# Linear attention in a four-layer kernel: key feature innermost, and query work kept in PSUM

### What does this kernel compute?

```python
q, k, v = (qkv[:, :nH], qkv[:, nH:2 * nH], qkv[:, 2 * nH:])
q = jax.nn.softmax(q, axis=-1) * Hs ** (-0.5)
k_exp = jnp.exp(k - jnp.max(k, axis=2, keepdims=True))
k_exp_cumsum = jnp.cumsum(k_exp, axis=2)
kv_outer = jnp.einsum('bhtc,bhtd->bhtcd', k_exp, v)
kv_cumsum = jnp.cumsum(kv_outer, axis=2)
kv = kv_cumsum / (k_exp_cumsum[..., None] + 1e-09)
xo = jnp.einsum('bhtc,bhtcd->bhtd', q, kv)
...
return xo @ W_out.T
```

### What was edited?

The outer products, and with them the sums and products, are laid out with the key feature innermost, so that the sum over keys reads neighbouring elements. VectorE does that sum for all 36 groups. The copy of the queries out of PSUM goes away: `query_shift` reads bank 5. From the third tile on, key sums at the queries, denominators and logarithms stand in bank 7. The variance goes to bank 5, so that the centred values can stay in bank 4, where `normalise` reads them. In foreign tiles `sum_upto` is split: one place is added after the second group, the last one behind the fourth multiplication; the scan of the key sums and the normalisation come behind the fourth sum over keys.

```diff
+        def var_bank(t):
+            return 5 if 0 < t < NF - 1 else post_bank(t)
+        def sums_bank(t):
+            return 7 if t > NO else 5
+        def centred(t):
+            return yc if var_bank(t) == post_bank(t) else bank[:, post_bank(t), :]
...
-                ko = room_of(kexp, t)[:, at].rearrange("p (h c o) -> p h c o", c=HS, o=1)
-                vo = room_of(val, t)[:, at].rearrange("p (h o d) -> p h o d", o=1, d=HS)
-                return pl.tensor_tensor(to.rearrange("p (h c d) -> p h c d", c=HS, d=HS),
+                ko = room_of(kexp, t)[:, at].rearrange("p (h o c) -> p h o c", c=HS, o=1)
+                vo = room_of(val, t)[:, at].rearrange("p (h d o) -> p h d o", o=1, d=HS)
+                return pl.tensor_tensor(to.rearrange("p (h d c) -> p h d c", c=HS, d=HS),
...
-            def evac_queries(t):
-                act.wait_ge(s("q_ps"), t + 1)
-                ge(act, s("qsh_done"), t)
-                a.activation(qtok, bank[:, 5, :], ACT.Copy).then_inc(s("qtok_done"), 1)
...
-                a.activation(lz, eq, ACT.Ln, scale=float(HS) ** 0.5).then_inc(s("lz_done"), 1)
+                den = bank[:, 7, :] if t > NO else eq
+                a.activation(den if t > NO else lz, den, ACT.Ln, scale=float(HS) ** 0.5).then_inc(s("lz_done"), 1)
...
             def queries(t):
+                if t > NO:
+                    pe.wait_ge(s("lnv_done"), t - 2)
...
             def turn_sums(t):
...
+                if t > NO:
+                    pe.wait_ge(s("st_done"), kept_before[-1])
+                    pe.wait_ge(s("qd_done"), t)
...
-                    t_ = tp(bank[:, 5, c * P:(c + 1) * P], at_queries, ident)
+                    t_ = tp(bank[:, sums_bank(t), c * P:(c + 1) * P], at_queries, ident)
...
             def group_out(g):
...
-                for i in range(HS):
-                    t_ = mm(to, prod[g % 2][:, i * P:(i + 1) * P], ident, start=(window == 0 and i == 0), stop=(i == HS - 1))
+                t_ = mm(to, xo[g % 2], ident, start=False, stop=True) if window else tp(to, xo[g % 2], ident)
...
             def variance(t):
...
-                mm(bank[:, post_bank(t), :], jmat, sq, start=True, stop=True).then_inc(s("var_ps"), 1)
+                if t:
+                    pe.wait_ge(s("kexp_done"), parts_before[min(t + 4, NF)])
+                mm(bank[:, var_bank(t), :], jmat, sq, start=True, stop=True).then_inc(s("var_ps"), 1)
...
-            def sum_upto(t):
...
+            def add_place(t, r):
+                acc = upto[t % 2]
+                dve.wait_ge(s("place_done"), LATE * (t - NO) + r - EARLY + 1)
+                if r < BLOCK - WANT:
+                    v_.tensor_tensor(acc, acc, single_at(r), ALU.add).then_inc(s("place_added"), 1)
+                else:
+                    dve.wait_ge(s("place_added"), t - NO + 1)
+                    v_.tensor_tensor(acc, acc, single_at(r), ALU.add).then_inc(s("upto_done"), 1)
...
-                v_.tensor_tensor(heads(qsh), heads(qtok), wide(qmax, HS), ALU.subtract).then_inc(s("qsh_done"), 1)
+                v_.tensor_tensor(heads(qsh), heads(bank[:, 5, :]), wide(qmax, HS), ALU.subtract).then_inc(s("qsh_done"), 1)
...
-                v_.tensor_tensor(lz, qsh, lz, ALU.subtract).then_inc(s("qd_done"), 1)
+                v_.tensor_tensor(lz, qsh, bank[:, 7, :] if t > NO else lz, ALU.subtract).then_inc(s("qd_done"), 1)
...
-                v_.tensor_tensor(xnorm, yc, rstd, ALU.mult).then_inc(s("xnorm_done"), 1)
+                v_.tensor_tensor(xnorm, centred(t), rstd, ALU.mult).then_inc(s("xnorm_done"), 1)
...
-                v_.tensor_reduce(heads(xo[i % 2]), prod[g % 2].rearrange("p (c h d) -> p h d c", c=HS, d=HS), AX,
+                v_.tensor_reduce(heads(xo[g % 2]), prod[g % 2].rearrange("p (h d c) -> p h d c", c=HS, d=HS), AX,
...
-                    if c == CH - 1 and t:
+                    foreign = t >= NO
+                    if c == CH - 1 and t and not foreign:
                         normalise(t - 1)
                     by_query(g)
+                    if c == CH - 1 and foreign and more:
+                        add_place(t + 1, BLOCK - WANT)
                     over_keys(g)
...
-                    if c == 2 and t + 2 < NF:
+                    if c == (CH - 1 if foreign else 2) and t + 2 < NF:
                         key_sums(batch_of(t + 2))
...
-                    if NO <= t < NF - 1 and c == 1:
-                        sum_upto(t + 1)
+                    if foreign and more and c == 1:
+                        add_place(t + 1, EARLY)
+                    if c == CH - 1 and foreign:
+                        normalise(t - 1)
```

More of the change, by code:

```diff
@@ L103, in stack_model @@
             kept_before.append(kept_before[-1] + (not last))
-    by_vector = [CH * t + c for t, c, _, _ in groups if not (t == NF - 1 or c == 2)]
     def batch_of(t):
@@ L214, in stack_model @@
         val = [cw.take(T) for _ in range(2)]
-        qtok = cw.take(TILE)
+        cw.take(TILE)
         qsh, eq, lz, qn, qT, zq = (cw.take(TILE) for _ in range(6))
@@ L732, in evac_yc @@
                 ge(act, s("xnorm_done"), t)
-                a.activation(yc, bank[:, post_bank(t), :], ACT.Copy)
+                if var_bank(t) == post_bank(t):
+                    a.activation(yc, bank[:, post_bank(t), :], ACT.Copy)
                 a.activation(sq, bank[:, post_bank(t), :], ACT.Square).then_inc(s("sq_done"), 1)
@@ L737, in scale_of @@
                 act.wait_ge(s("var_ps"), t + 1)
-                a.activation(lnv, bank[:, 4, :], ACT.Ln, bias=eps_c[:]).then_inc(s("lnv_done"), 1)
+                a.activation(lnv, bank[:, var_bank(t), :], ACT.Ln, bias=eps_c[:]).then_inc(s("lnv_done"), 1)
                 act.wait_ge(s("lnv_done"), t + 1)
@@ L760, in _ @@
             key_exp(0)
-            evac_queries(0)
             evac_values(0)
@@ L801, in _ @@
                 if t == 0:
-                    evac_queries(1)
                     key_exp(1)
@@ L832, in _ @@
                     evac_kexp(t + 2)
-                if ahead:
-                    evac_queries(t + 2)
                 if more:
@@ L1101, in turn_kexp @@
                 if t == 0:
-                    pe.wait_ge(s("qtok_done"), 1)
+                    pe.wait_ge(s("qsh_done"), 1)
                 ge(pe, s("zs_done"), t)
@@ L1119, in turn_sums @@
                     pe.wait_ge(s("zq_done"), t - NO + 1)
-                pe.wait_ge(s("qtok_done"), t + 1)
+                pe.wait_ge(s("qsh_done"), t + 1)
                 if t == 0:
@@ L1133, in turn_queries @@
                 else:
-                    pe.wait_ge(s("qtok_done"), t + 2)
+                    pe.wait_ge(s("qsh_done"), t + 2)
                 for c in range(CH):
@@ L1185, in group_out @@
                     ge(pe, s("xoT_sb"), t)
[L1186 to L1189, removed]
+                pe.wait_ge(s("xo_done"), g + 1)
                 to = bank[:, 6, c * P:(c + 1) * P]
@@ L1613, in query_shift @@
             def query_shift(t):
-                dve.wait_ge(s("qtok_done"), t + 1)
+                dve.wait_ge(s("q_ps"), t + 1)
                 ge(dve, s("eq_done"), t)
                 ge(dve, s("qd_done"), t)
-                v_.tensor_reduce(qmax, heads(qtok), AX, ALU.max).then_inc(s("qmax_done"), 1)
+                v_.tensor_reduce(qmax, heads(bank[:, 5, :]), AX, ALU.max).then_inc(s("qmax_done"), 1)
                 dve.wait_ge(s("qmax_done"), t + 1)
-                v_.tensor_tensor(heads(qsh), heads(qtok), wide(qmax, HS), ALU.subtract).then_inc(s("qsh_done"), 1)
+                v_.tensor_tensor(heads(qsh), heads(bank[:, 5, :]), wide(qmax, HS), ALU.subtract).then_inc(s("qsh_done"), 1)
             def query_sum(t):
@@ L1628, in denominator @@
                 dve.wait_ge(s("qsum_done"), t + 1)
-                v_.scalar_tensor_tensor(heads(eq), heads(bank[:, 5, :]), ATTN_EPS, wide(qsum, HS),
+                to = bank[:, 7, :] if t > NO else eq
+                v_.scalar_tensor_tensor(heads(to), heads(bank[:, sums_bank(t), :]), ATTN_EPS, wide(qsum, HS),
                                         ALU.add, ALU.mult).then_inc(s("zs_done"), 1)
@@ L1633, in query_less @@
                 dve.wait_ge(s("lz_done"), t + 1)
-                v_.tensor_tensor(lz, qsh, lz, ALU.subtract).then_inc(s("qd_done"), 1)
+                ge(dve, s("qn_done"), t)
+                v_.tensor_tensor(lz, qsh, bank[:, 7, :] if t > NO else lz, ALU.subtract).then_inc(s("qd_done"), 1)
             def normalise(t):
@@ L1645, in by_query @@
                     dve.wait_ge(s("qn_done"), t + 1)
[L1647 to L1650, removed]
+                ge(dve, s("xo_done"), g - 1)
                 n, nh = P // 2, NH // 2
@@ L1653, in by_query @@
                     dve.wait_ge(s("window_ps"), 2 * g + h + 1)
-                    to = prod[g % 2].rearrange("p (c h d) -> p h c d", h=NH, d=HS)[:, h * nh:(h + 1) * nh]
-                    sums = bank[:, h, :].rearrange("p (h c d) -> p h c d", c=HS, d=HS)
```

(22 more changed lines are left out.)

### What does the profiler show before the change?

The page is one execution under the profiler, slowest core; times in us unless marked ns, Lnnn a source line. Parts: engine busy times, 40 slices in busy tenths (PEclk is TensorE's granted clock), DMA queues, the critical chain, the costliest instruction groups (busy, mean ns, idle before and its releaser), DMA issues.

```text
span 579.4 us, 6945 instructions; the slowest of 8 cores (576.0 to 579.4 us)
## 1 busy us (share of the span) xinstructions
PE 507.1 (88%) x2178; PEld 340.7 (59%) x2178; DVE 464.5 (80%) x659; ACT 265.7 (46%) x438; POOL 351.5 (61%) x322
## 2 busy tenths in 40 slices
PE   4878789697789897989999999898899979989797
PEld 3555556364436554446776777575576646766575
DVE  0699898979999999858579868887877787888733
ACT  0352535152423353322744566453454824534886
POOL 3349959998939797820246676668585645565100
PEclk9889789798979999989999999998999998989799
DMA  8700101000100000100000000000000000000001
GB/s 234 236 9 29 36 2 38 0 34 3 37 0 1 36 1 1 38 0 0 1 2 1 2 0 2 0 1 1 2 0 1 0 2 1 2 1 1 0 0 38
DMA packets 3076, 11.45 MB, mean 20 GB/s; under 512 B 416, under 2 KB 1008, under 8 KB 2784
## 3 DMA queue, kind: packets, MB, share of 16 engines
q1 hardware_dynamic: 2448, 9.84, 5.3%
q10 hardware_dynamic: 288, 0.66, 0.4%
q0 software_dynamic: 304, 0.51, 0.3%
HBM read 10.49 MB, written 0.52 MB: 19 GB/s over the span
## 4 chain that ended last, share of the span: by engine, by line
PE 47%; DVE 30%; issue 11%; POOL 4%; ACT 4%; DMA 2%; DVEq 0%; ACTq 0%; POOLq 0%
PE bank L1310 6%; PE bank L1155 5%; PE bank L1311 5%; PE bank L1312 5%; PE bank L1167 3%; DVE work L1875 3%; DVE work L1884 3%; PE bank L1200 3%; DVE work L1634 2%; POOL h_lo L613 2%; DMA shape_c<-in_shape_c 2%; PE bank L1341 2%; PE bank L1150 2%; DVE work L1640 2%; DVE prod_b L1658 2%
## 5 line engine op out<-in xcount | busy, mean ns | idle before, releaser
L613 POOL TENSOR_TENSOR h_lo<-work,h_hi 128x512 fp32r<-128x512 f32 x81 | 105.4, 1303 | 115.4 <-ACT h_hi L862 107.1
L936 ACT ACTIVATE work<-bank,vec 128x512 f32<-128x512 f32 x81 | 55.6, 686 | 86.4 <-PE bank L1312 86.1
L1875 DVE SCALAR_TENSOR_TENSOR work<-bank,vec,work 128x512 f32<-128x512 f32 x81 | 60.8, 750 | 28.0 <-ACT work L936 18.0
L1310 PE MATMUL bank<-t_hi,w_lo 128*128 128x512 f32 x162 | 79.0, 488 | 0.6 <-ACT work L853 0.6
L515 POOL TENSOR_TENSOR x<-work 128x1024 f32<-128x1024 f32 x26 | 56.6, 2179 | 19.5 <-issue 8.6
L1311 PE MATMUL bank<-t_lo,w_hi 128*128 128x512 f32 x162 | 65.6, 405 | 0.0
L1312 PE MATMUL bank<-t_hi,w_hi 128*128 128x512 f32 x162 | 65.3, 403 | 0.0
L515 POOL TENSOR_TENSOR work<-work 128x1024 f32<-128x1024 f32 x23 | 51.7, 2267 | 17.7 <-ACT work L692 11.4
L862 ACT ACTIVATE h_hi<-work 128x512 fp32r<-128x512 f32 x81 | 50.6, 625 | 23.3 <-DVE work L1884 13.8
L1884 DVE TENSOR_TENSOR work<-work,bank 128x512 f32<-128x512 f32 x72 | 49.5, 687 | 14.2 <-PE bank L1341 10.5
L1167 PE MATMUL bank<-work,shape_c 128*128 128x512 f32 x60 | 34.5, 705 | 20.8 <-DVE work L1658 20.8
(11 more groups left out here) (326 smaller groups left out, 1175.2 us busy)
## 6 DMA issues: line engine op xcount, KB each, us to landing
xT<-in_keys_x SPq DMA_DIRECT2D x8, 512.0 KB, 3.5
x<-in_token_x SPq DMA_DIRECT2D x1, 1792.0 KB, 22.4
x<-in_w_moe SPq DMA_DIRECT2D x1, 1728.0 KB, 17.3
x<-in_token_x SPq DMA_DIRECT2D x1, 512.0 KB, 10.0
tern_w<-in_tern_w SPq DMA_DIRECT2D x1, 512.0 KB, 4.6
out<-work SPq DMA_DIRECT2D x4, 128.0 KB, 2.0
w_l<-in_w_l SPq DMA_DIRECT2D x1, 458.0 KB, 22.4
shape_c<-in_shape_c ACTq DMA_DIRECT2D x1, 384.0 KB, 11.6
```

The lines of the kernel that those rows point to most:

```text
L613: pl.tensor_tensor(h_lo[v % DEEP][:], hid[v % DEEP], h_hi[v % DEEP][:].bitcast(F32), ALU.subtract).then_inc(s("h_lo_done"), 1)
L936: a.activation(silu[v % DEEP], bank[:, v % 2, :], ACT.Silu, bias=vcol("b1", u) if u < PAIRS else vcol("sb1")).then_inc(s("silu_done"), 1)
L1310: mm(to, w_lo[:, blk, :], hi, start=start, stop=False)
L1875: v_.scalar_tensor_tensor(upb[v % DEEP], bank[:, 2 + v % 2, :], vcol("b3", u) if u < PAIRS else vcol("sb3"), silu[v % DEEP], ALU.add, ALU. ...
```

### How long did it take before?

| | before |
|---|---|
| median of 3 runs | 581.74 us (581.39 to 584.01) |
| profiled execution: time, span of the slowest core | 581.25 us, 579.4 us |
| busy share of the span: TensorE, VectorE, ScalarE, GpSimd | 88%, 80%, 46%, 61% |
| attention | up to about 280 us of the span |
| busy in 182 to 209 us (27 us, about one foreign tile): TensorE, VectorE, ScalarE, GpSimd | 24.61, 26.21, 11.16, 23.61 us |
| granted clock in that stretch | 1.00 |
| subtraction of the query maximum (L1619), 20 to 270 us | 9 of 1208 ns |
| eight small matmuls for one `c == 2` group (L1200), at 200.60 us | 1.95 us |

### Did it help?

Run time went down by 1.0%.

The kernel takes 576.53 us (median of 4 runs, 574.51 to 577.23), the kernel before 581.59 us. The ratio is 0.990, 95% interval 0.9878 to 0.9923: 5 us less, about a third of the 15.7 us forecast, and outside the range of 558 to 575 us. The profiled execution took 576.48 us, its slowest core (core 4) 572.9 us. In some runs of these kernels the cores of one die show a lower granted clock and take longer; times here are medians of the other runs, and traces are read on core 4, which was not so slowed in any of them.

What follows compares the result with a forecast made beforehand. The prediction took VectorE's order of work to bound the kernel. Savings of 13 us in the foreign tiles, 2 in the own tiles and 1 in the last led from 581.59 us to 566 us, range 558 to 575 us.

Steps and rivals of the forecast that it cites:

- That VectorE's order of work sets the pace of the foreign tiles: Foreign tiles: VectorE is busy for all but about 1 us of 26.15 us, so its order of work sets the end.
- the new price of each instruction that was named: VectorE, foreign tiles: key sum 1.96 to 1.21 us, normalisation saving about 1.7, logarithm subtraction and denominators 0.8, query shift 0.5.
- That the foreign tiles follow each other every 26.15 us: Before the change, all seven foreign tiles were taken to follow each other at 26.15 us, from key exponentials at 183.43 and 209.58.
- That only 2 of the 4 us that VectorE saves arrive in a tile: Foreign tile: VectorE's work 4 us shorter, but a chain over ScalarE and TensorE holds the tile at 24.1 us.
- That all foreign tiles together give 13 us: Foreign tiles: two us saved in each, over six or seven tiles, are 13 us.
- The danger that was named: Foreign tiles: port contention stretches the last place's addition, tiles grow to about 27 us, kernel ends at 589; slower given 0.06.
- The last tile, rid of 7 us of matmuls on TensorE, 1: Last tile: losing 7 us of TensorE matmuls was to save 1 us.
- The experts behind stay as they are: Experts behind the attention: no change in their time was expected.
- The two own tiles give 2: The two own tiles, ahead of the foreign ones: 2 us saved together.

### Why the kernel gained a third of the forecast

The main cause: the change gained 15.5 us in the foreign tiles (13 were forecast) and gave back 8.9 us at both ends of the attention (4.8 in the two own tiles, 4.1 in the last tile), where VectorE took over sums that TensorE had done and TensorE then waited for VectorE, and 3.4 us in the experts behind, whose first 10 us ran at a granted clock of 0.54. With the last tile alone put back entirely (layout, its sums on TensorE, normalisation ahead of the fourth multiplication) the kernel took 570.9 us; with the third sum of the two own tiles alone put back on TensorE 570.0 us; with both 563.7 us, against 576.5 us as changed, 581.6 us before and 566 us forecast.

Stretch by stretch, on the same core of both traces (us):

| stretch | forecast | before | changed | difference |
|---|---|---|---|---|
| up to the first multiplication | none | 30.5 | 29.0 | -1.5 |
| own tiles | -2 | 61.1 | 65.9 | +4.8 |
| foreign tiles but the last | -13 | 168.6 | 153.1 | -15.5 |
| last tile, to the first expert matmul | -1 | 16.9 | 21.0 | +4.1 |
| experts and all behind | none | 300.5 | 303.9 | +3.4 |
| sum | -16 | 577.6 | 572.9 | -4.7 |

- That VectorE's order of work sets the pace of the foreign tiles, and the new price of each instruction that was named: right. The sum over keys measured 1.22 us against 1.96, the normalisation from PSUM 0.66 against 2.37, the subtraction of logarithms 0.68 against 1.50. VectorE was busy for 153.3 of 168.6 us before and for 138.5 of 153.1 us after, so it lost 14.8 us of work and the tiles 15.5.
- That the foreign tiles follow each other every 26.15 us: wrong, but for two of the six. The distances were 31.6, 36.3, 25.2, 26.2, 26.2 and 23.2 us.
- That only 2 of the 4 us that VectorE saves arrive in a tile, because the key maximum stands too near the first multiplication and a chain over ScalarE and TensorE runs on from it: right in the tile it was worked out for, 24.1 us counted, 24.47 measured, from 26.15. Its four parts, from the key maximum to the second, third and fourth multiplication and back to the maximum, were counted as 7.9, 4.6, 2.8 and 8.8 us; from the key exponential, which starts as the maximum ends, they measured 7.0, 4.5, 2.6 and 10.3 us. The last is longer since the addition behind the fourth multiplication took 2.76 us and not 1.2, beside GpSimd's outer product.
- That all foreign tiles together give 13 us: near, but by luck in part. The first of them gave 8.8 us (31.6 to 22.8), since a wait of TensorE of 5.46 us ahead of its fourth window sums was gone, which the forecast did not count; the other five gave 6.7 us and not 10, and one of them grew by 1.4.
- The danger that was named, that the last addition would hold up TensorE's window sums and GpSimd's outer products, tiles grow to 27 us and the kernel end at 589 us (0.85 us over seven tiles makes 588): it took 2.76 us in two of the six tiles, but TensorE waited only 0.74 us for it, and the tile took 24.5 us.
- "The last tile, rid of 7 us of matmuls on TensorE, 1": this step failed, and with the clock behind it it cost the most, 8.5 us against the forecast. Taking the matmuls away shortened nothing: VectorE got 1.22 us more behind each multiplication, TensorE waited for it, and the normalisation that the router waits for went behind the fourth sum. Moving the normalisation back alone cut the tile from 21.0 to 18.6 us; the other 1.7 us of growth were not tested apart. The tile grew by 4.1 us instead of shrinking by 1.
- "The experts behind stay as they are": false, though no instruction of theirs changed. TensorE was busy for 13.3 of 21.0 us in the last tile, with waits of 3.3 and 2.3 us at its end, and its first 10 us of expert matmuls ran at a granted clock of 0.54: 32 matmuls instead of 55, and from the sixth expert product on everything came 2.6 us later behind the first expert matmul (19.75 us against 17.16). With matmuls of zeros in TensorE's waits of this tile, and nothing else changed, the same 10 us ran at 1.00 and the stretch to the end took 302.3 us, 1.6 less. The Trainium skill, page "TensorE: Matmul & The Clock Gate", section "HAM oscillation — how this bites in real kernels", describes a kernel in which TensorE's clock falls after each of its waits; the trace agrees, 0.54 behind the waits and 1.00 without them.
- "The two own tiles give 2": this term, for which no working was given, is the largest single miss, 6.8 us; they grew by 4.8 us. VectorE was busy there for 57.6 of 61.1 us before and for 59.5 us after: its sums over keys took 1.9 us less, but its four additions beside GpSimd 3.3 us more. In the second own tile TensorE, without the third sum, stood idle for 6.00 us until VectorE's fourth multiplication, and the window sums behind took 3.75 us instead of 1.95. With the third sums of both tiles put back on TensorE the own tiles took 60.6 us, although a sum then cost TensorE 3.98 us.

What the runs do not settle is where the clock falls later. With the last tile put back the experts began as before, and yet the stretch from their first matmul to the end took 303.3 us on most cores, 300.5 before; with the own sums on TensorE besides, it took 300.4 to 302.4 us. With the normalisation alone put back the last tile was 2.4 us shorter, and that stretch took 302.9 to 303.2 us on four cores and 306.3 to 306.6 us on the other four, so that the whole took 575.8 us. The same instructions thus take 3 us more or less from core to core, at a later granted clock of 0.95 to 0.97; what sets it was not found. The foreign tiles show the same: on core 4 they were 4 us shorter in both kernels with the own sums on TensorE, but cores 2 and 3 of the changed kernel had 150.3 and 149.1 us as well, where its other six had 153.1 or 153.2.

### What carries over to other kernels?

Price a change of the work's division stage by stage, by which engine has time to spare there: the change paid in the foreign tiles, where VectorE had been relieved of 4 us, and a sum moved from TensorE to VectorE cost in the first and last tiles, where VectorE's busy time grew (57.6 to 59.5 us, 13.3 to 18.1 us). That the moved sum itself paid in the foreign tiles was not tested. Nor does one steady tile stand for all: price the first ones too. Where an edge tile has other work in the list (gates, router input), keep its old order until the trace says otherwise. And an idle stretch of TensorE ahead of a dense stage can cost twice: once itself and once in the clock of what follows.

### What did the runs show of the hardware?

- The same 16 records of small fp32 matmuls took 1.95 us with neighbouring weight columns and 3.84 to 3.98 us with weights 8 elements (32 bytes) apart. On VectorE, a sum of 1024 elements took 1.96 us when read 512 bytes apart and 1.22 us in order. The Trainium skill, page "SBUF — State Buffer", section "Door 1: The DMA port swizzle (why `[64,N]` ≈ `[32,N]`)", says that fp32 can be strided for free only within lines of 16 bytes; both measurements agree.
- A layout that is good for one engine's sum is thus bad for the other's. In the last tile, where TensorE was busy for 16.3 of 16.9 us with the sums in the old layout, moving them back without the layout made the kernel 2.9 us slower, and with the layout 5.7 us faster; in the own tiles, where TensorE had waited 6.00 us, moving two sums back paid even so.
- VectorE's instructions with two SBUF operands stretch beside GpSimd, whatever their size: 1.2 to 2.97 us for 128x1024, and the mask of 128x8 elements took 0.84 us on average where it took 0.25. In the kernel before, the normalisation from SBUF took 2.4 to 2.8 us six times, and 0.69 us in the last tile, where GpSimd does nothing. With one operand in PSUM, 128x512 took 0.66 to 0.70 us. The Trainium skill, page "SBUF — State Buffer", section "Who interferes with whom", says that VectorE's second SBUF input comes through an interface shared with GpSimd; these rows agree.
